# Attention with all pages fetched by register-addressed loads on one queue, stores on ScalarE's queue, query split earlier

## The chip, the cores and the metric

The kernel runs on one core of a Trainium2 chip. The time is that of one execution on the device, in microseconds (us), as the median of three runs: 2843.92 us (2843.22 to 2844.03). A core has TensorE (PE, with its weight loads as PEld), VectorE (DVE), ScalarE (ACT), GpSimd (POOL) and SyncE (SP). Each works through its own instructions in order, and each can put DMAs on a queue; the transfers themselves are made by 16 DMA engines that all queues share. SP computes nothing here: it waits, works out addresses in registers and issues DMAs.

## What is computed

Two layers on an input of 64 sequences x 32 tokens x 512. The first is a long convolution with a mixture-of-experts feed-forward, the second a grouped-query attention over a paged cache with another feed-forward. The change is in the attention alone:

```
q = rope(rmsnorm(x Wq)), k = rope(rmsnorm(x Wk)), v = x Wv      # 32 query heads, 8 key heads, 128 wide
kc = k_cache[block_table], vc = v_cache[block_table]            # 16 pages of 32 keys for each sequence
k_all = concat(kc, k); v_all = concat(vc, v)                    # 512 + 32 = 544 keys
scores = q k_all^T / sqrt(128), -1e30 where a cached key is at or past cache_seqlen
o = softmax(scores) v_all
```

The block table is data: which 16 of the 64 pages a sequence uses is known only when the kernel runs.

## The kernel before

Stages run one after the other, with a barrier between: taps and convolution, first feed-forward, projections (`project`), `attention`, `output_projection`, second feed-forward. Attention lies between about 951 and 2337 us of the profiled execution.

Attention takes one sequence after the other, and in it 8 units, one for each key head. A unit's 128 rows are the 4 query heads of that key head x 32 tokens. All engines run the same list of 64 x 8 units through `turns`: in step u an engine handles unit u in its part `live(0)`, unit u-2 in its part `live(2)`, and so on, in the order in which the parts stand in `step`. So the offsets say how many steps lie between two parts of one unit.

For every sequence these are loaded, two sequences ahead into one of two buffers:

- the queries, `at_qk` (128 x 1024), by SP, line 943;
- 16 pages of transposed keys of 128 x 256 (128 KB each) from `k_t` into `at_kt`. SP fetches 10 of them (`OWN`, lines 956 to 962): for each page a register load of the page number from `at_page` with a check of its bounds (line 961), then a DMA with that register in its address (line 962). POOL fetches the other 6 by indirect gathers (line 998), from row numbers that DVE works out once and POOL copies (lines 1012, 1013);
- the sequence's own 32 keys, by SP, line 965;
- 16 pages of values (4 gathers of 128 rows of 4096 bytes into `at_v_raw`), all by POOL, line 998;
- the sequence's own values, `at_v_new`, by four small SP DMAs (line 948).

SP's list for a sequence b is: wait until b's queries are split, load queries of b+2; wait until b's keys are split (`s_lo`), load keys of b+2; wait until b's value products are done (`s_nw`), load own values of b+2; wait for b's output (`s_o`), store it (line 954).

The products of queries and keys use a split of float32 in a high and a low part: ACT makes `q_hi` (line 1183), DVE `q_lo` (1148), `k_hi` (1127) and `k_lo` (1130) for two key heads at a time. A unit then takes: six score matmuls (line 1047, three products x two halves of 288 columns, since 18 pages' worth of columns are kept: 16 cached, 1 own, 1 of padding); mask, scale and row maximum on DVE (1142); exponential on ACT (1178); four transposes on PE (1056), copied out by ACT (1169); four value matmuls (1070). Every fourth unit adds the own values (1075), the normalisation `o_n` (DVE, 1117), four transposes (1082) and a copy to `at_ot` by ACT (1164).

In before, the key split stands at `live(0)`, the scores and the softmax at `live(2)`, transposes at `live(4)`, value products at `live(5)`, `o_n` and its transposes at `live(6)`, the copy to `at_ot` at `live(7)`. DVE makes `q_lo` in two halves as the last thing of steps 1 and 3 of a sequence. PE needs the first half in step 2, the second in step 6.

Of the kernel before, what the change touches and what calls it, by code (L numbers as in the profile page):

```python
# [15 lines left out]
F32 = mybir.dt.float32  # L16
# [862 lines left out]
def attention(nc, ps, dram, cst, k_t, qk_t, v_own, o_t):  # L879
# [9 lines left out]
    OWN = 10  # L889
    NPG = NPP + 2  # L890
    HALF = NPG // 2
    W = HALF * PSIZE
    SC = 1.0 / math.sqrt(D)
    with ExitStack() as ctx:
# [4 lines left out]
        pagef = sb("pagef", [P, B * KC])  # L899
        rows = sb("rows", [P, B * KC], U32)  # L900
        page = sb("page", [P, B * NPP], I32)
        pagef_k = sb("pagef_k", [P, B * NPP])
        rows_k = sb("rows_k", [P, B * NPP], U32)
        idx = sb("idx", [P, 2, KC], U32)
        idx_k = sb("idx_k", [P, 2, NPP], U32)
        kt = sb("kt", [P, 2, NPG, HK * PSIZE])
        k_hi, k_lo = (sb(n, [P, 2, NPG, 2 * PSIZE], F32R) for n in ("k_hi", "k_lo"))
# [4 lines left out]
        mask = sb("mask", [P, 2, 2, W])  # L912
        sm = sb("sm", [P, 2, 2, W])
# [7 lines left out]
        s_rows = sem("rows")  # L921
        s_in, s_v, s_one, s_idx, s_mask, s_qhi, s_qlo, s_hi, s_lo, s_s, s_max, s_e, s_ri, s_nc, s_c, s_cn, s_pt, s_wn, s_pv, s_nw, s_on, s_tr, s_o = (
            sem(n) for n in ("in", "v", "one", "idx", "mask", "qhi", "qlo", "hi", "lo", "s", "max", "e", "ri", "nc", "c", "cn",
                             "pt", "wn", "pv", "nw", "on", "tr", "o"))
        s_passed = [sem("passed_pool"), sem("passed_vector")]
        s_k, s_kp, s_vr, s_qk, s_vn, s_ot = (
            [sem(f"{n}{q}") for q in range(2)] for n in ("k", "kp", "vr", "qk", "vn", "ot"))
# [3 lines left out]
        flat = lambda x: x.rearrange("p a b -> p (a b)")  # L931
        steps = lambda e, step: turns(e, B * UB, PER, 9, step)

        with nc.Block() as block:
            @block.sync
            def _(e):
                e.dma_start(leni[:, :], bass.AP(tensor=dram["itok_B_207_1644"].tensor, offset=0, ap=[[0, P], [1, B]])).then_inc(s_in, 16)
                src = bass.AP(tensor=dram["itok_Bx16_0_63"].tensor, offset=0, ap=[[0, P], [1, B * NPP]])
                e.dma_start(page[:, :], src).then_inc(s_in, 16)
# [4 lines left out]

                def load_v(b, q):
                    own = v_own[bass.ds(b * S, S), :] if not isinstance(b, int) else v_own[b * S:(b + 1) * S, :]
                    for r in range(QU):
                        e.dma_start(v_new[r * S:(r + 1) * S, q, :, r * D:(r + 1) * D],
                                    own.rearrange("s (t g d) -> s t g d", t=2, g=QU)[:, :, r, :]).then_inc(s_vn[q], 16)
# [17 lines left out]
                e.wait_ge(s_in, 32)  # L967
                for q in range(2):
                    load_queries(q, q)
                    load_keys(q, q)  # L970
                    if q == 0:
                        e.wait_ge(s_one, 1)
                    load_v(q, q)
# [10 lines left out]
                store(B - 2, 0)  # L984
                store(B - 1, 1)
                for q in range(2):
                    e.wait_ge(s_ot[q], 16 * B // 2 + 16)

            @block.gpsimd
            def _(e):  # L990
                e.memset(v_new[:, :, :, :], 0.0).then_inc(s_one, 1)
                e.memset(kt[:, :, NPP + 1, :], 0.0).then_inc(s_one, 1)
                e.memset(mask[:, :, :, :], 0.0).then_inc(s_one, 1)
                e.wait_ge(s_one, 3)
                e.memset(mask[:, :, 1, W - PSIZE:W], NEG).then_inc(s_one, 1)

                def gather(cache, out, index, sem_q):
                    e.indirect_dma_start(out=out, out_offset=None, in_=cache,  # L998
                                         in_offset=bass.IndirectOffsetOnAxis(ap=index, axis=0)).then_inc(sem_q, 16)

                def gather_keys(q):
                    for n in range(OWN, NPP):
                        gather(k_t, kt[:, q, n, :], idx_k[:, q, n:n + 1], s_k[q])

                def gather_values(q):
                    for c in range(KC):
                        gather(dram["v_cache"], v_raw[:, q, c, :], idx[:, q, c:c + 1], s_vr[q])

                def indices(b, q):

                    cut = lambda x, n: x[:, b * n:(b + 1) * n] if isinstance(b, int) else x[:, bass.ds(b * n, n)]
                    e.tensor_copy(idx_k[:, q, :], cut(rows_k, NPP)).then_inc(s_idx, 1)
                    e.tensor_copy(idx[:, q, :], cut(rows, KC)).then_inc(s_idx, 1)

                e.wait_ge(s_rows, 2)
                for q in range(2):
                    indices(q, q)
                    e.wait_ge(s_idx, 2 * q + 2)
                    gather_keys(q)
                    gather_values(q)  # L1020
                with e.Fori(0, B // 2 - 1) as i:
                    for q in range(2):
                        b = i * 2 + q
                        wait_apart(e, s_passed[0], (s_lo, (b + 1) * (UB // 2)))
                        indices(b + 2, q)
                        wait_apart(e, s_passed[0], (s_idx, (b + 3) * 2))
                        gather_keys(q)
                        wait_apart(e, s_passed[0], (s_nw, (b + 1) * 2))
                        gather_values(q)

            @block.tensor
            def _(e):
                ident = cst[:, C_ID:C_ID + P]

                def step(i, j, u, live):
                    if live(2):
                        m, jj = u - 2, j - 2
# [6 lines left out]
                        mine, cols = slice(g * P, (g + 1) * P), slice((g % 2) * PSIZE, (g % 2 + 1) * PSIZE)  # L1044
                        for a, b, first, end in ((q_hi, k_hi, True, False), (q_hi, k_lo, False, False), (q_lo, k_hi, False, True)):
                            for h in range(2):
                                last = e.matmul(ps[:, 2 * r + h, 0:W], a[:, q, mine], b[:, w, h * HALF:(h + 1) * HALF, cols],  # L1047
                                                start=first, stop=end)
                        last.then_inc(s_s, 1)
                    if live(4):  # L1050
                        m, jj = u - 4, j - 4
# [331 lines left out]
```

## Time and profile before

| | |
|---|---|
| median of three runs | 2843.92 us |
| the profiled execution | 2845.26 us, its span 2843.5 us |
| attention stage in it | about 951 to 2337 us |
| granted TensorE clock, mean | 0.967 |
| busy over the span: PE, DVE, ACT, POOL | 91%, 67%, 45%, 45% |
| DMA traffic over the span | 508.5 MB, 179 GB/s |

The profile's busy time of an engine counts its computing instructions. Register, branch, semaphore and DMA-issuing instructions don't count, so SP has no busy time at all; what SP does is read from the rows of its queue (SPq). There a row with a count merges several DMA issues of one line, from the start of the first to the end of the last. A bracket behind a row gives the idle time ahead of it and the instruction that ended it.

### The profile page before, as it was taken

Reading aid. Unit: us, or ns where it says so; the run is one execution under the profiler, and the core shown is the slowest. Engines: PE = TensorE matmul, PEld = TensorE weight load, DVE = VectorE, ACT = ScalarE, POOL = GpSimd, SP = SyncE. Lnnn points to the kernel's source line nnn. Section 1 sums busy time; section 2 is a strip of 40 time slices with the busy share of each in tenths; the row PEclk is TensorE's granted clock in tenths of the full one; section 3 lists DMA queues with packets and bytes.
Section 4 is the critical chain, followed back from the end, with each engine's and each line's share of the span. In section 5 each row is a group of like instructions: output and inputs, shape, how many; then the busy total and the mean of one; then the engine's idle time right before and its main releaser. Section 6 shows DMA issues by size and latency. Waiting matters only on the chain. (4 is left out here: it accounts for less than half of the span.)

```text
span 2843.5 us, 54531 instructions
## 1 busy us (share of the span) xinstructions
PE 2573.6 (91%) x15632; PEld 2166.8 (76%) x15632; DVE 1911.0 (67%) x3330; ACT 1279.5 (45%) x3654; POOL 1286.0 (45%) x1193
## 2 busy tenths in 40 slices
PE   2479799999999699999999999999999979999989
PEld 1444587877877599899899898998998977777733
DVE  5142599999990388787888888787887864344311
ACT  1101355555552266666666666666666651111100
POOL 3070266666660456656556556566566522121000
PEclk8689999999999799999999999999999999999989
DMA  5532133333333677877777878777778754434212
GB/s 196 167 114 74 65 108 94 94 106 95 95 98 111 203 254 253 273 249 263 271 243 269 266 245 273 260 248 273 254 256 274 246 162 136 128 103 118 74 52 89
DMA packets 395520, 508.53 MB, mean 179 GB/s; under 512 B 39858, under 2 KB 303314, under 8 KB 394962
## 3 DMA queue, kind: packets, MB, share of 16 engines
q1 hardware_dynamic: 340178, 323.35, 34.9%
q0 software_dynamic: 55296, 184.59, 19.6%
q8 instruction: 25, 0.41, 0.1%
q14 instruction: 21, 0.17, 0.0%
HBM read 407.07 MB, written 100.75 MB: 179 GB/s over the span
## 5 line engine op out<-in xcount | busy, mean ns | idle before, releaser
L998 POOL DMA_INDIRECT at_v_raw<-v_cache,at_idx x256 | 401.5, 1568 | 390.0 <-PE ps L1075 330.9
L1070 PE MATMUL ps<-at_v_raw,at_pt 128*128 128x128 f32 x4096 | 541.0, 275 | 0.0
L1070 PEld LDWEIGHTS ps<-at_v_raw,at_pt 128*128 128x128 f32 x4096 | 497.7, 192 | 0.0
L1169 ACT ACTIVATE at_pt<-ps 128x512 f32<-128x512 f32 x512 | 304.9, 596 | 394.5 <-PE ps L1056 394.5
L847 POOL TENSOR_TENSOR pr_m<-pr_qn,tb 128x256 f32<-128x256 f32 x320 | 331.7, 1056 | 319.0 <-DVE pr_qn L816 303.8
L1142 DVE CUSTOM_DVE_ANT_0 at_sm<-ps,at_mask 128x576 f32<-128x576 f32 x512 | 385.7, 753 | 100.4 <-PE ps L1047 82.7
L998 POOL DMA_INDIRECT at_kt<-k_t,at_idx_k x384 | 379.9, 989 | 148.3 <-issue 97.5
L1178 ACT ACTIVATE at_pr<-at_sm,at_nm 128x544 f32<-128x544 f32 x512 | 383.6, 749 | 131.6 <-DVE at_nm L1142 131.2
L1047 PE MATMUL ps<-at_k_hi,at_q_hi 128*128 128x288 f32 x1024 | 306.0, 380 | 90.0 <-DVE at_q_lo L1148 89.2
L1130 DVE TENSOR_TENSOR at_k_lo<-at_kt,at_k_hi 128x1152 fp32r<-128x1152 f32 x256 | 342.6, 1338 | 0.0
L700 PE MATMUL ps<-pr_hi,xh 128*128 (+1 forms) x768 | 316.0, 411 | 23.0 <-DVE pr_lo L689 14.6
L1056 PE MATMUL ps<-constants,at_pr 128*128 128x128 f32 x2048 | 307.4, 273 | 0.2 <-ACT at_pt L1169 0.2
L702 PE MATMUL ps<-pr_hi,xl 128*128 (+1 forms) x768 | 302.0, 393 | 0.0
L701 PE MATMUL ps<-pr_lo,xh 128*128 (+1 forms) x768 | 301.7, 393 | 0.0
L1047 PEld LDWEIGHTS ps<-at_k_hi,at_q_hi 128*128 128x128 f32 x1024 | 165.7, 192 | 166.0 <-DVE at_nm L1142 76.8
L774 ACT ACTIVATE pr_sq<-ps 128x128 f32<-128x128 f32 x640 | 168.1, 277 | 234.5 <-DVE pr_ss L809 226.4
L1056 PEld LDWEIGHTS ps<-constants,at_pr 128*128 128x128 f32 x2048 | 252.2, 141 | 0.4 <-issue 0.4
L1282 DVE TENSOR_TENSOR att<-att,ps 128x512 f32<-128x512 f32 x128 | 79.4, 682 | 218.2 <-PE ps L1302 218.2
L1047 PE MATMUL ps<-at_k_hi,at_q_lo 128*128 128x288 f32 x1024 | 222.1, 299 | 0.0
L1300 PE MATMUL ps<-op_o_hi,op_w_hi 128*128 128x512 f32 x512 | 205.4, 401 | 18.2 <-DVE op_o_lo L1273 18.2
L1047 PE MATMUL ps<-at_k_lo,at_q_hi 128*128 128x288 f32 x1024 | 221.3, 298 | 0.0
L1127 DVE CAST at_k_hi<-at_kt 128x1152 fp32r<-128x1152 f32 x256 | 198.8, 777 | 10.8 <-DMA at_kt<-k_t,at_idx_k 10.8
(204 smaller groups left out, 4463.2 us busy)
## 6 DMA issues: line engine op xcount, KB each, us to landing
at_kt<-k_t SPq DMA_DIRECT2D x640, 128.0 KB
qk_t<-pr_stage SPq DMA_DIRECT2D x160, 256.0 KB, 2.3
at_qk<-qk_t SPq DMA_DIRECT2D x64, 512.0 KB
o_t<-at_ot SPq DMA_DIRECT2D x64, 512.0 KB
op_o_raw<-o_t SPq DMA_DIRECT2D x32, 1024.0 KB, 5.7
pr_raw<-wqkv SPq DMA_DIRECT2D x12, 1024.0 KB, 5.9
s_k_in<-k_cache SPq DMA_DIRECT2D x16, 512.0 KB, 7.0
k_t<-s_k_out SPq DMA_DIRECT2D x16, 512.0 KB, 6.3
```

The costliest lines, as they stand in the source:

```text
L700: e.matmul(out, xh[:, k, cols], hi, start=(k == 0), stop=False)
L701: e.matmul(out, xh[:, k, cols], lo, start=False, stop=False)
L702: last = e.matmul(out, xl[:, k, cols], hi, start=False, stop=(k == KB - 1))
L847: ins = e.tensor_tensor(heads(m2[:, q, :])[:, :, a], heads(qn[:, q, :])[:, :, b], table(tb, i, j - 3, a), ALU.mult)
L998: e.indirect_dma_start(out=out, out_offset=None, in_=cache, in_offset=bass.IndirectOffsetOnAxis(ap=index, axis=0)).then_inc(sem_q, 16)
L1047: last = e.matmul(ps[:, 2 * r + h, 0:W], a[:, q, mine], b[:, w, h * HALF:(h + 1) * HALF, cols], start=first, stop=end)
L1056: last = e.transpose(ps_w[:, c * P:(c + 1) * P], pr[:, w, k, c * P:(c + 1) * P], ident)
L1070: last = e.matmul(ps[:, 5 + w, k * D:(k + 1) * D], pt[:, r, c * P:(c + 1) * P], v_raw[:, q, c, g * D:(g + 1) * D], start=(k == 0 and c == ...
L1130: e.tensor_tensor(k_lo[:, w, :, :], raw, k_hi[:, w, :, :].bitcast(F32), ALU.subtract).then_inc(s_lo, 1)
L1142: e.tensor_tensor_reduce(out=sm[:, r, :, :], in0=ps[:, 2 * r:2 * r + 2, 0:W], in1=mask[:, q, :, :], scale=-SC, scalar=3e38, op0=ALU.add, o ...
L1169: e.activation(pt[:, r, :], ps_w, ACT.Copy).then_inc(s_pt, 1)
L1178: e.activation(pr[:, w, k, :], flat(sm[:, r, :, :])[:, 0:NKEY], ACT.Exp, bias=nm[:, at], scale=-1.0, accum_out=su[:, at]).then_inc(s_e, 1)
```

## The change

Everything is within `attention`.

- POOL issues no more gathers, and DVE works out no row numbers. All 16 key pages and all 16 value pages are fetched by SP with page numbers in registers; a value page is a DMA of its own, of 32 rows x 4096 bytes. The page numbers are loaded four at a time, without the check of bounds.
- The own values and the output store move from SP's queue to ACT's. ACT issues the four own-value DMAs of b+2 right behind its second copy to `at_ot`, and the store one step later.
- Key split, scores, softmax and all behind them move two steps later (`live(0)` becomes `live(2)` and so on). The mask and `q_lo` stay at `live(0)`; `q_lo` is made in steps 1 and 2, and PE needs its halves in steps 4 and 8.
- The padding page is gone: 544 columns instead of 576, in halves of 272. `k_hi` and `k_lo` are laid out with each head's 544 keys in a row, so the split reads and writes in runs of 32 elements.

The diff, cut to its core:

```diff
-    OWN = 10
-    NPG = NPP + 2
-    HALF = NPG // 2
-    W = HALF * PSIZE
+    NPG = NPP + 1
+    W = NKEY // 2
...
-        k_hi, k_lo = (sb(n, [P, 2, NPG, 2 * PSIZE], F32R) for n in ("k_hi", "k_lo"))
+        k_hi, k_lo = (sb(n, [P, 2, 2, NKEY], F32R) for n in ("k_hi", "k_lo"))
...
-                def load_keys(b, q):
-
-                    for n in range(OWN):
-                        at = b * NPP + n
-                        at = slice(at, at + 1) if isinstance(at, int) else bass.ds(at, 1)
-                        number = e.value_load(page[0:1, at], min_val=0, max_val=PAGES - 1)
-                        e.dma_start(kt[:, q, n, :], k_t[bass.ds(number * P, P), :]).then_inc(s_kp[q], 16)
+                def numbers(b, n):
+
+                    at = b * NPP + n
+                    at = slice(at, at + PPT) if isinstance(at, int) else bass.ds(at, PPT)
+                    return nc.values_load_multi_w_load_instructions(
+                        page[0:1, at], engines=[mybir.EngineType.SP], min_val=0, max_val=PAGES - 1,
+                        skip_runtime_bounds_check_because="the block table holds numbers of pages of the cache")[1]
+
+                def load_keys(b, q, free=0):
+                    for n in range(0, NPP, PPT):
+                        pages = numbers(b, n)
+                        if n == 0:
+                            wait(e, s_lo, free)
+                        for k, number in enumerate(pages):
+                            e.dma_start(kt[:, q, n + k, :], k_t[bass.ds(number * P, P), :]).then_inc(s_kp[q], 16)
...
+                def load_values(b, q, free=0):
+                    for n in range(0, NPP, PPT):
+                        pages = numbers(b, n)
+                        if n == 0:
+                            wait(e, s_nw, free)
+                        for k, number in enumerate(pages):
+                            e.dma_start(v_raw[k * PSIZE:(k + 1) * PSIZE, q, n // PPT, :],
+                                        dram["v_cache"][bass.ds(number * PSIZE, PSIZE), :]).then_inc(s_vr[q], 16)
...
                         e.wait_ge(s_qlo, (b + 1) * 2)
                         load_queries(b + 2, q)
-                        e.wait_ge(s_lo, (b + 1) * (UB // 2))
-                        load_keys(b + 2, q)
-                        e.wait_ge(s_nw, (b + 1) * 2)
-                        load_v(b + 2, q)
-                        store(b, q)
+                        load_keys(b + 2, q, (b + 1) * (UB // 2))
+                        load_values(b + 2, q, (b + 1) * 2)
...
-                    if live(0) and j % UB in (1, 3):
+                    if live(0) and j % UB in (1, 2):
...
             @block.scalar
...
+                    if live(10) and (j - 10) % UB == UB - 1:
+                        jj = j - 10
+                        store(i * 2 + jj // UB, (jj // UB) % 2)
+                    if live(9) and (j - 9) % QU == QU - 1:
...
                         e.activation(ot[:, q, t * QU * P:(t + 1) * QU * P], ps_x, ACT.Copy).then_inc(s_o, 1)
+                        if t == 1 and not (isinstance(b, int) and b + 2 >= B):
+                            e.wait_ge(s_nw, (b + 1) * 2)
+                            load_v(b + 2, q)
```

## Rows read from the trace of the kernel before

**Rows 1.** Windows: busy time of each engine, granted clock, DMA share, GB/s.
```profile
1000.00:1500.00 500.00, 476.85 (x3738) 448.58 (x3738) 401.16 (x779) 311.89 (x686) 297.33 (x284) 1.00 0.76 259
1480.85:1502.02 21.17, 20.16 (x159) 18.98 (x159) 17.02 (x34) 13.18 (x31) 12.56 (x13) 1.00 0.76 255
```

**Rows 2.** Timeline of PE: the first scores of two sequences, and a unit between.
```profile
1480.86 0.53 PE L1047 MATMUL ps<-at_k_hi,at_q_hi 128*128 128x288 f32 x2 [1.00 <-DVE at_q_lo L1148]
...
1483.37 0.43 PE L1047 MATMUL ps<-at_k_lo,at_q_hi 128*128 128x288 f32 x2
1483.63 0.43 PE L1047 MATMUL ps<-at_k_hi,at_q_lo 128*128 128x288 f32 x2
1483.90 0.60 PE L1056 MATMUL ps<-constants,at_pr 128*128 128x128 f32 x4
...
1502.02 0.53 PE L1047 MATMUL ps<-at_k_hi,at_q_hi 128*128 128x288 f32 x2 [1.01 <-DVE at_q_lo L1148]
```

**Rows 3.** Timeline of DVE ahead of that wait.
```profile
1478.01 1.35 DVE L1130 TENSOR_TENSOR at_k_lo<-at_kt,at_k_hi 128x1152 fp32r<-128x1152 f32 x1
1479.27 0.75 DVE L1142 CUSTOM_DVE_ANT_0 at_sm<-ps,at_mask 128x576 f32<-128x576 f32 x1
1479.95 0.69 DVE L1148 TENSOR_TENSOR at_q_lo<-at_qk,at_q_hi 128x512 fp32r<-128x512 f32 x1
1480.55 0.75 DVE L1127 CAST at_k_hi<-at_kt 128x1152 fp32r<-128x1152 f32 x1
```

**Rows 4.** Timeline of SP's queue over one sequence.
```profile
1493.84 0.33 SPq L943 DMA_DIRECT2D at_qk<-qk_t  x1
1496.50 11.10 SPq L962 DMA_DIRECT2D at_kt<-k_t  x10
1507.79 0.33 SPq L965 DMA_DIRECT2D at_kt<-qk_t  x1
1509.84 2.92 SPq L948 DMA_DIRECT2D at_v_new<-v_own  x4
1513.93 0.37 SPq L954 DMA_DIRECT2D o_t<-at_ot  x1
1514.58 0.34 SPq L943 DMA_DIRECT2D at_qk<-qk_t  x1
```

**Rows 5.** SP's instructions of lines 961, 962 and 948: ns min/median/max.
```profile
L961 SPq FUSED_REGOPS  x1260: 46/152/188, 956.0 to 2289.9; - x180
L961 SPq TENSOR_LOAD <-at_page x640: 262/269/1682, 955.4 to 2289.6; - x160
...
L962 SPq FUSED_REGOPS  x640: 51/51/62, 956.3 to 2290.2; - x160
L962 SPq MOVE at_kt<-k_t x640: 29/29/40, 956.4 to 2290.3; - x160
L962 SPq DMA_DIRECT2D at_kt<-k_t x640: 336/338/673, 956.4 to 2290.3; - x160
...
L948 SPq DMA_DIRECT2D at_v_new<-v_own x256: 563/572/1147, 967.3 to 2295.3; - x128
```

**Rows 6.** The first page-number load of one sequence alone, window 1494 to 1495.9.
```profile
L961 SPq TENSOR_LOAD <-at_page x1: 1582/1582/1582, 1494.5 to 1494.5; - x1
```

**Rows 7.** Timeline of SP's queue: DMAs issued back to back before the attention.
```profile
107.94 0.48 SPq L218 DMA_DIRECT2D taps<-s_zeros  x1
110.57 3.70 SPq L364 DMA_DIRECT2D cv_toe<-taps  x8
```

**Rows 8.** Waits of SP's queue: in total, times, longest.
```profile
SPq L948 <- PE ps L1075: 110.4, 62, 2.5
SPq L954 <- ACT at_ot L1164: 99.7, 64, 20.3
...
SPq L961 <- DVE at_k_lo L1130: 15.6, 31, 0.5
```

**Rows 9.** Timeline of ACT around its second copy to at_ot.
```profile
1492.03 0.58 ACT L1164 ACTIVATE at_ot<-ps 128x512 f32<-128x512 f32 x1
1492.50 0.59 ACT L1169 ACTIVATE at_pt<-ps 128x512 f32<-128x512 f32 x1
```

**Rows 10.** Timeline of PE in the next step, which needs that copy.
```profile
1493.85 0.60 PE L1056 MATMUL ps<-constants,at_pr 128*128 128x128 f32 x4
```

More of the change, by code:

```diff
@@ L898, in attention @@
         lenf = sb("lenf", [P, B])
[L899 to L905, printed above, removed]
+        page = sb("page", [1, B * NPP], I32)
         kt = sb("kt", [P, 2, NPG, HK * PSIZE])
-        k_hi, k_lo = (sb(n, [P, 2, NPG, 2 * PSIZE], F32R) for n in ("k_hi", "k_lo"))
+        k_hi, k_lo = (sb(n, [P, 2, 2, NKEY], F32R) for n in ("k_hi", "k_lo"))
         v_raw = sb("v_raw", [P, 2, KC, HK * D])
@@ L911, in attention @@
         q_hi, q_lo = (sb(n, [P, 2, HK * P], F32R) for n in ("q_hi", "q_lo"))
-        mask = sb("mask", [P, 2, 2, W])
-        sm = sb("sm", [P, 2, 2, W])
+        mask = sb("mask", [P, 2, NKEY])
+        sm = sb("sm", [P, 2, NKEY])
         pr = sb("pr", [P, 2, QU, NKEY])
@@ L920, in attention @@
         ot = sb("ot", [P, 2, UB * P])
[L921 to L927, printed above, removed]
+        s_in, s_page, s_len, s_one, s_mask, s_qhi, s_qlo, s_hi, s_lo, s_s, s_max, s_e, s_ri, s_nc, s_c, s_cn, s_pt, s_wn, s_nw, s_on, s_tr, s_o = (
+            sem(n) for n in ("in", "page", "len", "one", "mask", "qhi", "qlo", "hi", "lo", "s", "max", "e", "ri", "nc", "c", "cn",
+                             "pt", "wn", "nw", "on", "tr", "o"))
+        s_passed = sem("passed_vector")
+        s_kp, s_vr, s_qk, s_vn, s_ot = (
+            [sem(f"{n}{q}") for q in range(2)] for n in ("kp", "vr", "qk", "vn", "ot"))
         ps_w, ps_x = ps[:, 4, :], ps[:, 7, :]
-        flat = lambda x: x.rearrange("p a b -> p (a b)")
-        steps = lambda e, step: turns(e, B * UB, PER, 9, step)
+        steps = lambda e, step: turns(e, B * UB, PER, 11, step)
+        halves = lambda x: x.rearrange("p (h w) -> p h w", h=2)
         with nc.Block() as block:
@@ L943, in load_queries @@
                     e.dma_start(qk[:, q, :], src.rearrange("o d x -> (o d) x")).then_inc(s_qk[q], 16)
[L945 to L949, printed above, removed]
-                def store(b, q):
-                    e.wait_ge(s_o, (b + 1) * 2)
-                    dst = o_t[bass.ds(b, 1), :, :] if not isinstance(b, int) else o_t[b:b + 1, :, :]
-                    e.dma_start(dst.rearrange("o d x -> (o d) x"), ot[:, q, :]).then_inc(s_ot[q], 16)
-                def load_keys(b, q):
-                    for n in range(OWN):
-                        at = b * NPP + n
-                        at = slice(at, at + 1) if isinstance(at, int) else bass.ds(at, 1)
-                        number = e.value_load(page[0:1, at], min_val=0, max_val=PAGES - 1)
-                        e.dma_start(kt[:, q, n, :], k_t[bass.ds(number * P, P), :]).then_inc(s_kp[q], 16)
+                def numbers(b, n):
[11 more added lines that the diff above has]
+                            e.dma_start(kt[:, q, n + k, :], k_t[bass.ds(number * P, P), :]).then_inc(s_kp[q], 16)
                     cols = slice(HK * P, HK * P + HK * S)
@@ L965, in load_keys @@
                     e.dma_start(kt[:, q, NPP, :], src.rearrange("o d x -> (o d) x")).then_inc(s_kp[q], 16)
[L967 to L973, printed above, removed]
+                def load_values(b, q, free=0):
[6 more added lines that the diff above has]
+                                        dram["v_cache"][bass.ds(number * PSIZE, PSIZE), :]).then_inc(s_vr[q], 16)
+                load_queries(0, 0)
+                e.wait_ge(s_page, 16)
+                load_keys(0, 0)
+                load_values(0, 0)
+                load_queries(1, 1)
+                load_keys(1, 1)
+                load_values(1, 1)
                 with e.Fori(0, B // 2 - 1) as i:
@@ L991, in _ @@
                 e.memset(v_new[:, :, :, :], 0.0).then_inc(s_one, 1)
[L992 to L1029, printed above, removed]
+                e.memset(mask[:, :, :], 0.0).then_inc(s_one, 1)
             @block.tensor
@@ L1076, in step @@
                                      start=False, stop=True, skip_group_check=True).then_inc(s_nw, 1)
-                    if live(6) and (j - 6) % QU == QU - 1:
-                        jj = j - 6
+                    if live(8) and (j - 8) % QU == QU - 1:
+                        jj = j - 8
                         w = (jj // QU) % 2
@@ L1088, in _ @@
             def _(e):
-                line = Line(e, s_v)
-                v = lambda f: line(f(e))
-                e.wait_ge(s_in, 32)
-                for q in range(PPT):
-                    part = slice(q * PSIZE, (q + 1) * PSIZE)
-                    pages = page[part, :].rearrange("p (x f) -> p x f", f=PPT)[:, :, q:q + 1].rearrange("p x f -> p (x f)")
-                    v(lambda e, part=part, pages=pages: e.tensor_copy(pagef[part, :], pages))
-                v(lambda e: e.tensor_scalar(pagef[:, :], pagef[:, :], float(PSIZE), cst[:, C_MOD:C_MOD + 1], ALU.mult, ALU.add))
-                e.tensor_copy(rows[:, :], pagef[:, :]).then_inc(s_rows, 1)
-                v(lambda e: e.tensor_copy(pagef_k[:, :], page[:, :]))
-                v(lambda e: e.tensor_scalar(pagef_k[:, :], pagef_k[:, :], float(P), cst[:, C_ROW:C_ROW + 1], ALU.mult, ALU.add))
-                e.tensor_copy(rows_k[:, :], pagef_k[:, :]).then_inc(s_rows, 1)
-                v(lambda e: e.tensor_copy(lenf[:, :], leni[:, :]))
-                e.wait_ge(s_one, 4)
+                e.wait_ge(s_in, 16)
+                e.tensor_copy(lenf[:, :], leni[:, :]).then_inc(s_len, 1)
+                e.wait_ge(s_len, 1)
+                e.wait_ge(s_one, 2)
                 def step(i, j, u, live):
-                    if live(4) and (j - 4) % QU == QU - 1:
-                        jj = j - 4
+                    if live(6) and (j - 6) % QU == QU - 1:
+                        jj = j - 6
                         mine = slice(((jj // QU) % 2) * QU, ((jj // QU) % 2 + 1) * QU)
                         w = (jj // QU) % 2
-                        e.wait_ge(s_e, u - 4 + 1)
+                        e.wait_ge(s_e, u - 6 + 1)
                         e.tensor_copy(pr_new[:, w, :].rearrange("p (k s) -> p k s", s=S), pr[:, w, :, LK:NKEY]).then_inc(s_nc, 1)
                         e.reciprocal(ri[:, mine], su[:, mine]).then_inc(s_ri, 1)
-                    if live(6) and (j - 6) % QU == QU - 1:
-                        jj = j - 6
+                    if live(8) and (j - 8) % QU == QU - 1:
+                        jj = j - 8
                         w = (jj // QU) % 2
@@ L1136, in step @@
                     if live(2):
                         m, jj = u - 2, j - 2
+                        q, g, w = (jj // UB) % 2, jj % UB, (jj // 2) % 2
+                        if g == 0:
+                            e.wait_ge(s_kp[q], (i + jj // PER + 1) * 16 * NPG)
+                        two = lambda x: x[:, w, :, :].rearrange("p x (n k) -> p n x k", k=PSIZE)
+                        raw = kt[:, q, :, (g // 2) * 2 * PSIZE:(g // 2 + 1) * 2 * PSIZE].rearrange("p n (x k) -> p n x k", k=PSIZE)
@@ L1138, in step @@
+                        if g % 2 == 0:
+                            e.tensor_copy(two(k_hi), raw).then_inc(s_hi, 1)
+                        else:
+                            e.wait_ge(s_hi, i * UB + jj // 2 + 1)
+                            e.tensor_tensor(two(k_lo), raw, two(k_hi).bitcast(F32), ALU.subtract).then_inc(s_lo, 1)
+                    if live(4):
+                        m, jj = u - 4, j - 4
                         q, r, k, w = (jj // UB) % 2, jj % 2, jj % QU, (jj // QU) % 2
                         at = slice(w * QU + k, w * QU + k + 1)
-                        wait_apart(e, s_passed[1], (s_mask, i * 2 + jj // UB + 1), (s_s, m + 1), (s_e, m - 1))
@@ L1147, in step @@
+                    if live(0) and j % UB in (1, 2):
+                        q, half = (j // UB) % 2, j % UB - 1
+                        x = slice(half * QU * P, (half + 1) * QU * P)
                         e.wait_ge(s_qhi, i * 2 + j // UB + 1)
@@ L1153, in _, with load_v, store @@
             def _(e):
+                def load_v(b, q):
+                    own = v_own[bass.ds(b * S, S), :] if not isinstance(b, int) else v_own[b * S:(b + 1) * S, :]
+                    for r in range(QU):
+                        e.dma_start(v_new[r * S:(r + 1) * S, q, :, r * D:(r + 1) * D],
+                                    own.rearrange("s (t g d) -> s t g d", t=2, g=QU)[:, :, r, :]).then_inc(s_vn[q], 16)
+                def store(b, q):
+                    e.wait_ge(s_o, (b + 1) * 2)
+                    dst = o_t[bass.ds(b, 1), :, :] if not isinstance(b, int) else o_t[b:b + 1, :, :]
+                    e.dma_start(dst.rearrange("o d x -> (o d) x"), ot[:, q, :]).then_inc(s_ot[q], 16)
                 for q in range(2):
                     e.sem_inc(s_ot[q], 16)
+                e.wait_ge(s_one, 1)
+                for q in range(2):
+                    load_v(q, q)
                 def step(i, j, u, live):
-                    if live(7) and (j - 7) % QU == QU - 1:
-                        jj = j - 7
-                        q, t = (jj // UB) % 2, (jj // QU) % 2
+                    if live(10) and (j - 10) % UB == UB - 1:
+                        jj = j - 10
+                        store(i * 2 + jj // UB, (jj // UB) % 2)
+                    if live(9) and (j - 9) % QU == QU - 1:
+                        jj = j - 9
+                        q, t, b = (jj // UB) % 2, (jj // QU) % 2, i * 2 + jj // UB
                         if t == 0:
@@ L1177, in step @@
                         e.wait_ge(s_max, m + 1)
-                        e.activation(pr[:, w, k, :], flat(sm[:, r, :, :])[:, 0:NKEY], ACT.Exp, bias=nm[:, at], scale=-1.0,
+                        e.activation(pr[:, w, k, :], sm[:, r, :], ACT.Exp, bias=nm[:, at], scale=-1.0,
                                      accum_out=su[:, at]).then_inc(s_e, 1)
```

57 lines of the change are left out of this document (22 added, 35 removed).

## The prediction

> **What bounds the kernel now.** I read the windows first. Over 500 us in the middle of attention PE is busy 477 us at the full granted clock (2.4 GHz), DVE 401, ACT 312, POOL 297 [rows 1]. So PE sets the pace, with about 5% of holes. The timeline of PE gives the period and the hole: the first scores of two neighbouring sequences start at 1480.86 and 1502.02, so a sequence takes 21.16 us, and ahead of each stands one wait of 1.00 us for `q_lo` [rows 2]. DVE shows why. In step 1 it splits keys, takes a row maximum, and only then makes the first half of `q_lo`, which ends at 1480.64; the split keys that the scores also need had ended at 1479.36 [rows 3]. PE without that wait needs 21.16 - 1.00 = 20.16 us for a sequence, which is just its busy time in that window [rows 1].
>
> An engine that no busy time shows is SP. I read its queue over the same sequence [rows 4]: query load at 1493.84, next query load at 1514.58. In between stand 10 key pages (11.10 us), one own-key load, four own-value loads (2.92), one store. It has little air already: its waits in total are 110.4 us for PE, 99.7 for ACT (20.3 of them one wait at the end) and 15.6 for DVE over 62 sequences [rows 8], which is (110.4 + 79.4 + 15.6) / 62 = 3.3 us a sequence. SP works 21.16 - 3.3 = 17.9 us of 21.16. As the change moves 22 more pages onto it, this is where the time will be decided.
>
> **The change part by part.** First what PE gains. The `q_lo` wait goes: the half that PE needs in step 4 is made in step 1, three steps ahead. That is -1.00 us a sequence. What is late next is `k_lo`, which ended 0.28 us before PE was free (1479.36 plus the 0.22 us from 1480.64 to 1480.86 for the signal is 1479.58, against 1479.86) [rows 2, 3]; it has the same two steps as before, and shrinks with the columns. The scores shrink from 288 to 272 columns. Two matmuls of 288 take 1483.63 - 1483.37 = 0.26 us and again 0.27 [rows 2], so 0.133 each; 16/288 of it is 0.0074, and 48 of them a sequence give -0.35 us. PE's own floor is then 21.16 - 1.00 - 0.35 = 19.8 us.
>
> On DVE, the splits and the maximum get 5.6% fewer elements. But the split now goes in runs of 32. The cast to `k_hi` takes 0.75 us for 1152 elements while the subtraction to `k_lo` takes 1.35 [rows 3], so the cast has a faster form, and the new layout might lose it: 0 to 4 x 0.6 = 2.4 us a sequence on DVE. With 17.0 us busy [rows 1] DVE then has at most 19.4, still under PE's floor. I take 0; its cover is that floor. POOL loses its gathers, which nobody waited for; 0. DVE's page arithmetic goes from the start of the stage, and the first keys may land some 3 us sooner; 1 to 3 us once, within the rounding.
>
> Second, what SP gets. I build its list for a sequence. A page with its number in a register costs an address computation 0.051, a move 0.029 and the DMA 0.338 [rows 5], with the small gaps between. The gap between the last key page and the own keys contains just such a computation and move: 1496.50 + 11.10 = 1507.60 to 1507.79, 0.19 us [rows 4]. So one register-addressed DMA is 0.338 + 0.19 = 0.53 us.
>
> - 16 key pages: 8.5 us. Own keys and queries: 2 x 0.53 = 1.1.
> - 16 value pages at the same price: 8.5. No row shows a register-addressed DMA of 32 partitions with whole rows. Bounds: 0 more, or as much as the four own-value loads, also into 32 partitions, 0.572 instead of 0.338 [rows 5], which is +0.23 x 16 = +3.7. Nearest is the plain 32-row DMA of line 218, which took 0.48 where the eight of line 364, back to back with 128 partitions, took (3.70 - 0.43) / 7 = 0.47 each with 0.04 of gap, so 0.43 [rows 7]. That makes 0.05 more, x 16 = +0.8, which I take.
> - 8 loads of four page numbers. A load of one number is 0.269 and the address computation ahead of it 0.046 [rows 5], with two gaps 0.40; x 8 = 3.2. Four numbers in one instruction may take longer, up to four times 0.269, and the 0.152 behind each load [rows 5] is either the check of bounds, which goes, or waiting for the register, which stays. Bounds: 0 to 8 x (0.81 + 0.15) = +7.7. I take 0, the row as it stands, because one instruction is issued; the upper end goes to the range.
> - The first number of a sequence took 1.58 us, not 0.27 [rows 6]. One in ten before. I keep one: +1.3, with bounds 0 (it is new-sequence work that could hide) and 1.3 x 8 = 10 (if any load is slow while large rows are in flight, and the value pages are that).
> - Loop ends, waits' own instructions: from the end of the store to the next query 1514.58 - 1514.30 = 0.28, plus 0.1: 0.4.
> - Gone from SP: four own values, store, their waits.
>
> Sum: 8.5 + 1.1 + 8.5 + 0.8 + 3.2 + 1.3 + 0.4 = 23.8 us a sequence, against 19.8 for PE's floor and 21.16 now. With every doubtful term at its lowest, 21.7. So SP becomes the bound: with nothing to wait for it issues, and the double buffer can't help, as a queue that is slower than its consumer is late whatever the depth. 62 of 64 sequences are loaded in the loop: 62 x (23.8 - 21.16) = +164 us. The drain behind the last load is the same work as before. 2845.3 + 164 = 3009 for the profiled execution, 3008 for the median, which lies 1.3 us under it.
>
> A rule of the Trainium skill weighs here. The row says 0.269 for one number [rows 5]. The page "Runtime: NRT & Kernel Launch", section "Instruction fetch mechanics", says that a register load costs about 200 ns for each register, even in bulk. It speaks of loads from HBM; ours read on-chip memory, and no row here loads more than one. By that rule a load of four would be about 0.6 us longer, an estimate of 8 x 0.6 = 4.8 us a sequence and some +300 us more on the time. My sum stays with the row.
>
> Third, ACT. Four own-value DMAs now stand between the copy to `at_ot` and the copy to `at_pt` of that step. No row shows a DMA issued by ACT; bounds are 0 and SP's 2.92 us for the same four [rows 4]. I take SP's. Behind them waits the `at_pt` copy, which ran from 1492.50 to 1493.09 [rows 9], and PE's next transposes at 1493.85 need it [rows 10]. With 0.2 for the signal the slack is 0.55, so PE stalls 2.92 - 0.55 = 2.4 us a sequence. PE's chain is then 19.8 + 2.4 = 22.2 us. This is hidden under SP's 23.8, but shows if SP is quicker than I think. The store (0.37) waits for nothing new, one step later. The DMA engines are 0.76 busy and move the same bytes as before [rows 1]; at 19.8 us a sequence that would be 0.81, so they don't bind.
>
> **The rivals.**
>
> *ACT binds.* SP's list is under 22.2 us (say the lowest terms hold) and the DMAs in ACT's queue hold PE: 62 x (22.2 - 21.16) = +64, 2908 us. For it: the order in ACT's list is plain. Against it: SP's lowest sum is hardly lower, 21.7.
>
> *PE binds, and the kernel is faster.* The place is SP's list: if a register-addressed DMA costs under about 0.45 us instead of 0.53 in a run of four (say that its address work runs beside the DMA before it), 34 of them are 15.3, loads 3.2, rest 0.4, in all 19, under PE's floor; and ACT's DMAs are issued while its copy to `at_ot` still runs, or cheaper than SP's, so that PE's stall is nil. Then 62 x (19.8 - 21.16) = -84: 2760 us. The point from which it decides is 21.16 us of SP's list and at once 1.36 us of ACT's stall. For it: the gaps and small instructions are 0.19 of each 0.53. Against: each of 640 pages shows them, and 0.338 is also about the median floor of every 128-partition DMA seen.
>
> *About the same.* SP at about 21.2, or a stall that eats the gain: 2845.
>
> *Loads are slow.* Number loads of four cost fourfold, or are slow beside value pages: 23.8 + 4 = 27.8 us, 62 x 6.6 = +412, 3256 us.
>
> **How the numbers follow.** SP binds at 21.9 to 26.4 us: 0.50. Slow loads beyond that: 0.10. ACT binds: 0.12. Same: 0.06. Faster: 0.22, a good part of it between 2760 and 2840, as only some of the two conditions may hold; this is more than the rows alone would give, since the decisive price is worked out from spacings that were never seen in runs of four. A measurement of this kernel can tell about 0.2% (6 us) from no change. Predicted is the likeliest, 3008 us. The range takes in ACT's case, no change and a part of the faster one at the low end, 2800, and SP at 26.4 us at the high end, 2845 + 62 x 5.24 = 3170. It leaves out some 0.10 on each side. The likeliest case's own range is 2890 to 3170.
>
> **What would show it.** Right: the queue of SP has no waits left, query loads stand 23 to 25 us apart, PE has its idle time ahead of `k_hi` or ahead of value matmuls, ended by DMAs (through DVE for keys), and DVE's busy share falls. Runs of four page DMAs last 3 x 0.53 + 0.34 = 1.9 us; a value run 2.1. Number loads are 0.27. ACT has 2.9 us of DMA issues behind every second copy to `at_ot`. `q_lo` is in nobody's wait. Wrong: query loads 19.8 to 20.5 us apart, with SP's waits above 1 us a sequence; or a PE stall ended by ACT's `at_pt` once a sequence with SP idle, which is the ACT case.

## The result and the profile after

| | before | after |
|---|---|---|
| median | 2843.97 us (8 runs) | 2895.36 us (8 runs, 2893.31 to 2901.49) |
| ratio to before | | 1.0184, 95% interval 1.0173 to 1.0195 |
| span of the profiled execution | 2843.5 us | 2895.4 us |
| last copy to `at_ot` begins | 2332.8 us | 2385.2 us |

The kernel became slower by 51 us. The forecast was slower by 164, to 3008 us. All of it lies in attention, whose last copy to `at_ot` begins 52.4 us later.

First the head of the page of after, then its windows in the middle of attention, with the columns of [rows 1].

```profile
span 2895.4 us, 55763 instructions
## 1 busy us (share of the span) xinstructions
PE 2570.3 (89%) x15632; PEld 2148.1 (74%) x15632; DVE 1866.3 (64%) x3321; ACT 1260.2 (44%) x3654; POOL 482.5 (17%) x423
```

```profile
1000.00:1500.00 500.00, 453.44 (x3554) 421.85 (x3551) 367.59 (x743) 290.06 (x653) 0.00 (x0) 0.99 0.85 248
1500.00:2000.00 500.00, 453.88 (x3583) 421.02 (x3583) 372.96 (x752) 290.66 (x657) 0.00 (x0) 1.00 0.85 250
```

PE is busy 453 us of 500, against 477 in [rows 1], at the same clock. It waits more, and the other engines too. POOL is idle, as it was meant to be. So no computing engine is full, and the queue of SP is to be read, over one sequence, as in [rows 4].

```profile
1504.40 0.35 SPq L934 DMA_DIRECT2D at_qk<-qk_t  x1
1505.45 9.48 SPq L950 DMA_DIRECT2D at_kt<-k_t  x16
1515.12 0.54 SPq L953 DMA_DIRECT2D at_kt<-qk_t  x1
1516.17 9.59 SPq L961 DMA_DIRECT2D at_v_raw<-v_cache  x16
1526.39 0.35 SPq L934 DMA_DIRECT2D at_qk<-qk_t  x1
```

From one query load to the next are 21.99 us, and every piece of them is an issue or a short gap: 0.35 + 0.70 + 9.48 + 0.19 + 0.54 + 0.51 + 9.59 + 0.63. The list of SP's waits has no entry for PE, DVE or ACT in attention any more, where [rows 8] had three. The mean over 50 sequences (from the 11th query load to the 61st) is 22.04 us; before it is 21.16. The first sequences are slower than that mean: over all 63 spacings of a sequence's first scores it is 22.10 us, against 21.15 before. 63 x 0.95 = 60 us, less an earlier start (first scores at 967.0 instead of 973.6 us) and 0.7 us at the end, is the difference that was measured.

The same lines of SP as in [rows 5], ns min/median/max, line 940 being the load of four page numbers:

```profile
L940 SPq TENSOR_LOAD <-at_page x512: 294/300/1585, 950.3 to 2360.6; - x171
...
L950 SPq FUSED_REGOPS  x1024: 46/46/61, 950.9 to 2351.0; - x171
L950 SPq MOVE at_kt<-k_t x1024: 29/29/29, 951.0 to 2351.1; - x171
L950 SPq DMA_DIRECT2D at_kt<-k_t x1024: 332/333/1127, 951.0 to 2351.1; - x171
...
L961 SPq DMA_DIRECT2D at_v_raw<-v_cache x1024: 315/316/1090, 961.8 to 2362.6; - x171
```

Four numbers in one load take 0.300 us, where one number took 0.269 [rows 5]. The 0.152 us that stood behind each load is gone with the check of bounds: an address computation takes 0.046. A value page of 32 rows takes 0.316, less than a key page of 128. These are medians, and each kind of row has long ones (1.585, 1.127, 1.090).

Who waited, over the whole execution (us in total, times, longest):

```profile
DVE at_k_hi L1073 <- DMA at_kt<-qk_t: 115.5, 54, 7.3
DVE at_q_lo L1095 <- ACT at_q_hi L1150: 91.6, 63, 3.8
...
PE ps L1011 <- ACT at_pt L1136: 72.7, 62, 1.2
```

DVE waits for the last key DMA in most sequences, about 2 us each time: that is SP being late. The two others are of ACT's list, which comes out in the timeline of ACT and of PE at the place of [rows 9] and [rows 10]:

```profile
1489.33 0.75 ACT L1145 ACTIVATE at_pr<-at_sm,at_nm 128x544 f32<-128x544 f32 x1 [0.85 <-DVE at_nm L1083]
1489.59 0.59 ACTq L1104 DMA_DIRECT2D at_v_new<-v_own  x1
1489.99 0.19 ACT L1145 ACTIVATION_READ_ACCUMULATOR at_pr<-at_sm,at_nm 128x1 f32 x1
1490.08 0.57 ACT L1128 ACTIVATE at_ot<-ps 128x512 f32<-128x512 f32 x1
1490.35 2.04 ACTq L1104 DMA_DIRECT2D at_v_new<-v_own  x3
1492.44 0.60 ACT L1136 ACTIVATE at_pt<-ps 128x512 f32<-128x512 f32 x1 [1.78 <-issue]
```

```profile
1493.18 0.63 PE L1011 MATMUL ps<-constants,at_pr 128*128 128x128 f32 x4 [1.17 <-ACT at_pt L1136]
```

The four issues do stand in the way of the `at_pt` copy, and PE does wait. But ACT's queue begins with them while the exponential ahead still runs (1489.59 lies inside the activation that starts at 1489.33 and ends at 1490.08), and so the stall is 1.17 us in the bracket instead of the 2.4 us foreseen.

### The profile page after: what moved, and what is told of

Read it like the earlier page. It is cut to its first block and busy times, and to the rows that moved or that the text cites. A ratio compares the mean times of both kernels' runs of the same rounds, so it can differ in the third digit from the quotient of the medians.

```text
span 2895.4 us, 55763 instructions
## 1 busy us (share of the span) xinstructions
PE 2570.3 (89%) x15632; PEld 2148.1 (74%) x15632; DVE 1866.3 (64%) x3321; ACT 1260.2 (44%) x3654; POOL 482.5 (17%) x423
## 5 line engine op out<-in xcount | busy, mean ns | idle before, releaser
L1083 DVE CUSTOM_DVE_ANT_0 at_sm<-ps,at_mask 128x544 f32<-128x544 f32 x512 | 368.2, 719 | 78.5 <-PE ps L1002 66.6
L1002 PE MATMUL ps<-at_k_hi,at_q_hi 128*128 128x272 f32 x1024 | 296.9, 371 | 49.0 <-DVE at_k_lo L1076 48.3
L1076 DVE TENSOR_TENSOR at_k_lo<-at_kt,at_k_hi 128x1088 fp32r<-128x1088 f32 x256 | 325.3, 1271 | 0.0
L1011 PEld LDWEIGHTS ps<-constants,at_pr 128*128 128x128 f32 x2048 | 240.5, 141 | 84.7 <-issue 84.7
L1208 POOL TENSOR_TENSOR op_w_lo<-op_w_raw,op_w_hi 128x512 fp32r<-128x512 f32 x32 | 51.9, 1626 | 1449.7 <-ACT op_w_hi L1220 1444.7
L1073 DVE CAST at_k_hi<-at_kt 128x1088 fp32r<-128x1088 f32 x256 | 193.1, 754 | 115.7 <-DMA at_kt<-qk_t 115.5
L1002 PE MATMUL ps<-at_k_hi,at_q_lo 128*128 128x272 f32 x1024 | 214.2, 291 | 0.0
L1002 PE MATMUL ps<-at_k_lo,at_q_hi 128*128 128x272 f32 x1024 | 213.4, 290 | 0.0
L1269 PE MATMUL ps<-op_o_hi,op_w_lo 128*128 128x512 f32 x512 | 205.1, 401 | 0.0
```

Source lines behind the costliest of these rows:

```text
L1076: e.tensor_tensor(two(k_lo), raw, two(k_hi).bitcast(F32), ALU.subtract).then_inc(s_lo, 1)
L1083: e.tensor_tensor_reduce(out=halves(sm[:, r, :]), in0=ps[:, 2 * r:2 * r + 2, 0:W], in1=halves(mask[:, q, :]), scale=-SC, scalar=3e38, op0= ...
```

## The experiments

The question after the result was which of the two queues sets 22.04 us, SP's or ACT's, since the forecast had put PE with ACT's stall at 22.2 us, closer than its own favourite's 23.8. And what is left if neither does. The period in each table row is the mean spacing of query loads over 50 sequences, worked out from the traces; the ratio is to the kernel before.

| | median | ratio, 95% interval | us a sequence |
|---|---|---|---|
| changed kernel | 2895.4 | 1.0184 (1.0173 to 1.0195) | 22.04 |
| e1: one batch of values by a fixed DMA | 2819.3 | 0.9915 (0.9898 to 0.9931) | 20.79 |
| e2: two batches | 2815.7 | 0.9900 (0.9884 to 0.9917) | 20.85 |
| e3: e2 and own values by POOL | 2729.9 | 0.9599 (0.9583 to 0.9615) | 19.48 |
| e4: own values and store back on SP | 3098.7 | 1.0897 (1.0879 to 1.0916) | 25.25 |
| e5: cached values by POOL's gathers | 2745.2 | 0.9652 (0.9639 to 0.9665) | 19.47 |
| e6: e5, query split one step ahead | 2818.2 | 0.9909 (0.9894 to 0.9925) | 20.69 |
| e7: changed, own values by POOL | 2888.8 | 1.0162 (1.0147 to 1.0178) | 21.94 |
| e8: e5 with 576 columns | 2764.8 | 0.9725 (0.9712 to 0.9738) | 19.79 |
| e9: e5, store by ACT | 2742.3 | 0.9645 (0.9630 to 0.9660) | 19.47 |

### Shorter lists for SP: e1, e2

In e1 the last four of the 16 value pages of a sequence, in e2 the last eight, are not those that the block table names: one fixed DMA of 128 rows stands for four pages. So these kernels, and e3, leave a part of the work out, while the bytes moved stay the same. The code behind a `#` is the other run's.

```diff
-                    for n in range(0, NPP, PPT):
+                    for n in range(0, 3 * PPT, PPT):      # e2: 2 * PPT
...
+                    for c in range(3, KC):                # e2: range(2, KC)
+                        e.dma_start(v_raw[:, q, c, :], dram["v_cache"][c * P:(c + 1) * P, :]).then_inc(s_vr[q], 16)
```

> The last four value pages of a sequence are fetched by one DMA of 128 fixed rows, so the same bytes move but SP issues three DMAs and one load of page numbers fewer; the values of those pages are then not those the block table names. Theory, SP's list sets the period (22.04 us a sequence in the changed kernel, with no waits in it): the list gets shorter by 3 x 0.51 + 0.38 + 0.12 = 2.0 us, to 20.0, and the next bound shows. That is PE with the stall that ACT's DMA issues cause, 19.8 + 1.2 = 21.0 us (1.17 us is what PE waited for at_pt once a sequence in the changed kernel), so 2895 - 62 x 1.04 = 2830 us. Rival, ACT's DMA issues already set 22.0 us: no change, 2895 us. Rival, the DMA engines at 0.85 busy set it: no change, 2895 us.

> As the run before, with the last eight value pages fetched by two fixed DMAs: SP's list is 4.0 us shorter than in the changed kernel, 18.0 us. Theory: SP no longer binds in either, so the same time as with one fixed batch, 2830 us, and SP shows waits of 3 us a sequence. If the time falls by a further 62 x 2 = 124 us, the ACT stall isn't the next bound. Rival, ACT or the DMA engines bind at 22 us: 2895 us.

With one batch less the period fell from 22.04 to 20.79 us, and with the second it did not fall further. SP had waits again:

```profile
SPq L961 <- PE ps L1032: 37.8, 49, 1.1
```

```profile
SPq L961 <- PE ps L1032: 135.3, 59, 2.9
```

The first is e1, the second e2. So SP had bound the changed kernel, and at 20.8 us something else takes over. Both were forecast at 2830 us, 11 and 14 us too high, and e2's waits at 3 us a sequence, where 135.3 / 62 = 2.2 came. The same bytes move, in rows of the same length, in fewer microseconds, so the transfers did not bind the changed kernel; that they don't bind e2 either, e3 shows.

### ACT freed as well: e3, e7

In both, the `load_v` of the changed kernel stands in POOL's list instead of ACT's; e3 is e2 with it, e7 the changed kernel with it.

```diff
             @block.gpsimd
...
+                with e.Fori(0, B // 2 - 1) as i:
+                    for q in range(2):
+                        b = i * 2 + q
+                        e.wait_ge(s_nw, (b + 1) * 2)
+                        load_v(b + 2, q)
```

> As the run before, and the four own-value DMAs of a sequence are issued by POOL instead of ACT. Theory: the stall of PE on at_pt goes, PE's floor of 19.8 us a sequence is left: 2845 - 62 x 1.36 = 2760 us. Rival, the stall was no bound: the same time as with two fixed batches on ACT.

> The changed kernel with the own values issued by POOL instead of ACT, and SP's list as it is. Theory, SP alone binds the changed kernel and ACT's stall is hidden under it: the same, 2895 us. Rival, the two add up: 62 x 1.3 = 80 us less, 2815 us.

The four kernels make a square. With SP's full list, taking the issues off ACT gives 22.04 to 21.94 us: next to nothing, and the intervals of the two ratios overlap. With SP's short list, it gives 20.85 to 19.48, 1.37 us a sequence and 86 us in all. The stall is real and hidden under SP's longer list in the changed kernel, not added to it. Here is e3 in the middle of attention:

```profile
1500.00:2000.00 500.00, 500.00 (x4060) 475.62 (x4059) 419.02 (x849) 330.93 (x745) 62.82 (x104) 1.00 0.89 283
```

PE has no hole left. e3 beat its forecast of 2760 us by 30: PE's floor is 19.48 us, not 19.8, which is 20 of them, and its first scores start 7.6 us earlier than before. The DMA engines ran at 0.89 busy and 283 GB/s there, so their 0.85 in the changed kernel was no limit.

### A longer list for SP: e4

```diff
+                        load_v(b + 2, q)
+                        store(b, q)
```

(in SP's loop behind `load_values`, and gone from ACT's list)

> The changed kernel with the own-value loads and the output store put back on SP's queue, behind the value pages. Theory, SP binds: its list grows by 4 x 0.75 + 0.53 = 3.5 us, to 25.6 us, so 2895 + 62 x 3.5 = 3112 us. Rival, ACT binds: relieved of its DMAs ACT lets PE run at its floor, so the kernel gets faster than 2895 us, towards 2760.

It rose to 3099 us, 25.25 us a sequence. The 3.2 us added compare with 3.5 expected. The ACT rival, which wanted a faster kernel, is out. PE's mean granted clock was lower too, 0.91 in the middle of attention, where it was 1.00 (the level of 2.4 GHz) in the changed kernel:

```profile
1500.00:2000.00 500.00, 435.50 (x3148) 406.21 (x3146) 322.95 (x653) 255.07 (x574) 0.00 (x0) 0.91 0.73 218
```

But PE stands idle for 13% of that window even so, and SP's queue has no wait for another engine between 1000 and 2550 us, so SP's list makes the time here and not the clock.

### A division that computes the right thing: e5, e6

e5 takes the cached values off SP again and gives them to POOL's four gathers a sequence, as before the change. Keys stay on SP with four numbers a load, own values and store are on SP, ACT issues nothing.

```diff
-                        load_values(b + 2, q, (b + 1) * 2)
+                        e.wait_ge(s_nw, (b + 1) * 2)
+                        load_v(b + 2, q)
+                        store(b, q)
...
             @block.gpsimd
...
+                        wait_apart(e, s_passed_pool, (s_nw, (b + 1) * 2))
+                        indices(b + 2, q)
+                        wait_apart(e, s_passed_pool, (s_idx, b + 3))
+                        gather_values(q)
```

e6 is e5 with the query split later, so that it stands one step ahead of the scores, as before:

```diff
-                    if live(0) and j % UB in (1, 2):
-                        q, half = (j // UB) % 2, j % UB - 1
+                    if live(0) and j % UB in (3, 5):
+                        q, half = (j // UB) % 2, (j % UB - 3) // 2
```

> The changed kernel with the values of the cache fetched by POOL's four indirect gathers a sequence, as in the kernel before, and the own values and the store issued by SP. SP then issues 22.0 - 8.4 - 4 x 0.37 + 3.5 = 15.6 us a sequence, ACT issues nothing, and neither binds. Theory: PE's floor as in the run with own values by POOL, 19.5 us a sequence, 2730 us. Rival, the gathers disturb VectorE or the transfers by more than a few per cent: 2760 us and more.

> As the run before, with the query split made in steps 3 and 5 instead of 1 and 2, so one step ahead of the scores, as in the kernel before. Theory: the wait of the kernel before is back in full, 1.25 us a sequence (the spacing of PE's matmuls there shows 1.25 us, the bracket only 1.00), so 64 x 1.25 = 80 us more, 2810 us. Rival, the bracket is the cost: 64 us more, 2794 us. Rival, the split's place costs nothing: 2730 us.

e5 took 2745 us, 3.5% less than the kernel before and 5% less than the changed one, and 15 more than its forecast. Its window shows PE full, beside POOL's gathers:

```profile
1500.00:2000.00 500.00, 500.00 (x4063) 475.62 (x4062) 420.23 (x846) 329.88 (x743) 123.58 (x128) 1.00 0.84 283
```

It has e3's period and is 15 us longer at the ends: its first scores start at 978.9 us, those of e3 at 966.0. In it the table goes to 128 partitions and SP waits 3.5 us for it, where it waits 1.1 us in the changed kernel; what makes up the rest stays open.

e6 was 73 us slower than e5, or 20.69 - 19.47 = 1.22 us a sequence; 80 us were forecast. The bracket for that wait is smaller, as it was in [rows 2]:

```profile
PE ps L1036 <- DVE at_q_lo L1138: 92.8, 64, 32.7
...
PEld ps L1036 <- DVE at_nm L1126: 73.7, 62, 1.2
```

(92.8 - 32.7) / 63 = 0.95 us is what the matmul's row says. The weight load of the same matmul waited 73.7 / 62 = 1.19, with another releaser named. A matmul's end is modelled, which makes its idle time the less certain of the two. The experiment agrees with the weight load.

### The columns: e8

e8 is e5 with the eighteenth page of padding back in keys, mask and scores.

```diff
-    NPG = NPP + 1
-    W = NKEY // 2
+    NPG = NPP + 2
+    W = NPG * PSIZE // 2
```

> The kernel with values by POOL's gathers, with the eighteenth page of padding put back, so that the scores take 288 columns instead of 272. Theory: PE's 48 score matmuls a sequence pay 0.43 us again, which is what the spacing of their starts shows, so 64 x 0.43 = 27 us on top of 2745, 2772 us. Rival, in proportion to the columns, as predicted: 0.35 us, 2767 us. Rival, the columns cost nothing: 2745 us.

19.79 - 19.47 = 0.32 us a sequence and 20 us in all. The proportional price, 0.35, was the better one; 0.43 was too much. PE, DVE's splits and the row maximum all get the columns back, so this is the price of the whole step.

### The slow load of page numbers: e9

```diff
-                        store(b, q)           # SP's loop
...
+                    if live(10) and (j - 10) % UB == UB - 1:      # ACT's list
+                        jj = j - 10
+                        store(i * 2 + jj // UB, (jj // UB) % 2)
```

> The kernel with values by POOL's gathers, with only the output store issued by ACT instead of SP. Time: one DMA issue of 0.36 us on ACT, which has idle time there; within 3 us of 2745. What it is for: the first load of page numbers of a sequence takes 1.0 to 1.8 us on SP in the kernel with the store just ahead of it. Theory, a load of page numbers is slow while the store's transfer reads SBUF: with the store at another moment the slow loads move to other batches or vanish. Rival, the first load of a sequence is slow by itself, or behind the query load: still 1.0 to 1.8 us for the first load of each sequence.

The time is 3 us under e5's, as forecast. The loads of page numbers (ns min/median/max), first e5, then e9:

```profile
L943 SPq TENSOR_LOAD <-at_page x256: 295/299/1769, 953.6 to 2185.8; - x128
```

```profile
L943 SPq TENSOR_LOAD <-at_page x256: 295/301/512, 953.7 to 2187.8; - x128
```

In e5, as in the kernel before, the slow load is the one that follows the store by 1 to 2 us. There are 61 such loads in e5; the 30 that start 1.0 to 1.5 us behind the store's issue have a median of 1.0 us (five of them are not slow), the 31 at 1.5 to 2.0 us one of 1.4, and the loads that start over 4 us behind it take 0.3. With the store on ACT's queue, at a moment when no load follows so closely, none is over 0.51. A store on ACT's queue does it too, when it is close: in the changed kernel the loads that start 0.5 to 2 us behind ACT's store have a median of 0.9 to 1.2 us, and there are 28 of them among 512. So it is not the first load of a sequence and not SP's own queue; it goes with the store.

But the time of the slow load did not go away in e9. It moved to the next instructions, the DMAs of key pages, which take 0.333 us otherwise. These are two of them, 2.2 and 3.3 us behind ACT's store:

```profile
L953 SPq DMA_DIRECT2D at_kt<-k_t x2: 902/902/902, 1498.5 to 1499.6; - x2
```

Of the 1024 key-page DMAs 117 took over 0.5 us in e9, against 49 in e5. Counted over 50 sequences as what loads and key pages take above their medians, SP loses 0.87 + 0.33 = 1.2 us a sequence in e5 and 0.01 + 0.88 = 0.9 in e9. The changed kernel loses 1.04: 0.34 in number loads, 0.27 in key pages, 0.30 in value pages, 0.13 in own keys; about a third of it lies not behind the store but up to 4 us behind ACT's own-value DMAs, and in e7, where POOL issues those, nothing lies there, but more behind the store, 0.9 in all. So loads of page numbers and page DMAs alike can be slow for a few microseconds behind another transfer. What they meet there is not shown by these runs.

## Why the prediction was half right

*PE's gain: right in kind, too small.* 1.35 us a sequence was foreseen; e3 and e5 show 21.16 - 19.47 = 1.69. The columns were 0.35 and measured 0.32. The query wait was taken as the 1.00 us of the bracket in [rows 2] and is 1.22 in e6. The rest, 0.15, has no run of its own. Of the expected next-late step, `k_lo`, nothing came: in the window of e5 PE is busy all the time, and the new layout with runs of 32 cost DVE nothing that shows there.

*SP becomes the bound: right.* It showed as written down: no waits left in SP's queue, DVE late on keys by DMAs, DVE's busy share down. The spacing of query loads, 22.04 us, lay under the 23 to 25 written down. e1 and e4 move the time with SP's list in both directions. The DMA engines did not bind, as foreseen, but their share was taken too low: 0.81 at 19.8 us a sequence, where e5 shows 0.84 and e3 0.89 at 19.5.

*The length of SP's list: the step that failed.* 23.8 us were foreseen, 22.04 measured. These are its terms, each with the small instructions and gaps that belong to it, measured as means over 50 sequences:

| | foreseen | measured |
|---|---|---|
| 16 key pages | 8.5 | 8.7 |
| queries and own keys | 1.1 | 1.2 |
| 16 value pages | 8.5 + 0.8 | 8.5 |
| 8 number loads, and the slow one | 3.2 + 1.3 | 3.3 |
| loop | 0.4 | 0.35 |

Two terms were mis-sized. A value page got 0.05 us on top for its 32 rows and was taken at 0.388 us, where it takes 0.316; long ones among them bring the 16 to 8.5, so the term was 0.8 us too big. The nearest row was a single DMA of another kind, 32 rows of 512 bytes from SBUF to DRAM [rows 7], and it had been read for its number of partitions. The number loads with the slow one were taken at 4.5 us and are 3.3. Half of the eight have no address computation of their own, and a load took 0.343 us in the mean, so the long ones cost 8 x 0.043 = 0.34 and not 1.3. The row of the slow load [rows 6] was read rightly, and a loss of nearly that size was there, 1.04 us a sequence, but most of it fell on DMAs. Without any such long instruction the list would be 21.0 us long, where 22.5 were foreseen: so 1.5 of the 1.8 us lie in the steady prices and 0.3 in the long instructions. What four numbers cost in one load, bounded at up to four times, is 0.031 more than one. The rule of the page "Runtime: NRT & Kernel Launch" of the Trainium skill on the cost of each register (section "Instruction fetch mechanics") would have given some 0.6 us a load more, an estimate; for this kernel's loads from on-chip memory the row 294/300 decides against it.

*How an error of 8% became a factor of three.* SP's list was overrated by 1.8 us in 23.8. But what counts is its distance to the 21.16 us of before: 2.6 was foreseen and 0.88 came. 2895 us lies at the very low end of the likeliest case's own range, 2890 to 3170. Two doubtful terms, the 32 rows and the slow load, had been taken above their lowest values. The sum of lowest values, 21.7, was the better forecast, but in part by luck: it has nothing for the long instructions, which made up for steady prices that even there were 0.7 us too high.

*ACT's stall: right that it exists and that SP hides it, too big.* 2.4 us were foreseen, 1.37 measured between e2 and e3. What was missed is that ACT's queue runs ahead of its activation: the first issue starts under the exponential. A second effect was missed: the issues stand just ahead of `q_hi` too, so DVE waits 91.6 / 63 = 1.45 us a sequence for it. Whether it costs PE anything is not shown apart from the first, as e3 removes both.

*The rival in which the kernel is faster.* It named two conditions, SP's list under 21.16 us and no stall by ACT. e1 to e3 fulfil them one by one, at 2819 and 2730 us. The first alone already gives a faster kernel, as the stall was worth 1.37 and not 2.4 us.

## What to carry to other kernels

A queue that only issues DMAs shows no busy time, yet it is an engine with a list: add up issue, address work and number loads for each round, and compare the sum with the round of the computing engines before more work is moved onto it. When the sum lands close to that round, the forecast is the difference of two near numbers; give each doubtful term its measured row or nothing, and ask of each slow row what stands ahead of it, as the change may move that too, and whether the lost time would only move to the next instruction. And where the bracket of a matmul and the idle time of its weight load differ, as 0.95 and 1.19 us did here, trust the bracket less, since it begins at a modelled end; the run without the wait gave 1.22.

## What the runs showed of the hardware

- A load of four page numbers from SBUF into registers took 0.300 us, of one 0.269 (medians of 512 and 640).
- SP issues register-addressed DMAs in a run at 0.53 us each for 128 rows (0.333 the DMA, the rest address work and gaps) and about 0.51 for 32 rows of 4096 bytes (0.316). The four own-value DMAs, also of 32 partitions but with a source in pieces of 512 bytes, took 0.572 each on SP [rows 5] and 0.580 on ACT (medians of 256).
- A load of page numbers that starts 0.5 to 2 us behind the issue of a 512 KB store mostly takes 0.6 to 1.8 us instead of 0.3 (0.6 to 0.9 in e4, up to 1.8 in e5), whichever queue issued the store. In e3 the 27 loads that start 2 to 3 us behind it took 1.0 to 1.3 too.
- Where page DMAs stand in that place instead, they take longer: 0.90 us instead of 0.333 for two of them in e9. SP lost 1.2 us a sequence in e5 and 0.9 in e9 in this way.
- The DMA engines sustained 283 GB/s at 0.84 (e5) to 0.89 (e3) busy beside a PE without holes.
